# A gated RMS norm whose root is taken on a few columns: means by one-column matmuls, Sqrt once a pair of units

**Trace summary.** The page is one execution under the profiler, slowest core; times in us unless marked ns, Lnnn a source line. Parts: engine busy times, 40 slices in busy tenths (PEclk is TensorE's granted clock), DMA queues, the critical chain, the costliest instruction groups (busy, mean ns, idle before and its releaser), DMA issues.

```text
span 2331.8 us, 37840 instructions
## 1 busy us (share of the span) xinstructions
PE 1893.7 (81%) x13360; PEld 1267.3 (54%) x13360; DVE 1621.9 (70%) x3706; ACT 1304.8 (56%) x2688; POOL 619.8 (27%) x599
## 2 busy tenths in 40 slices
PE   6999775987999999858876097889998898669796
PEld 4666563445777777633453064556565577524365
DVE  6787775775677677547848956888889556648653
ACT  4666542775777777725755335666766312337632
POOL 2112002202533333423003632333343001032025
PEclk9999996998999999978988598999999898869998
DMA  4000003410000000015301000000000100164022
GB/s 189 1 1 1 1 1 101 132 59 37 1 1 1 1 1 1 1 32 168 92 1 74 0 1 1 1 1 1 1 1 1 47 8 1 39 198 126 21 66 87
DMA packets 80011, 87.39 MB, mean 37 GB/s; under 512 B 6562, under 2 KB 70099, under 8 KB 78801
## 3 DMA queue, kind: packets, MB, share of 16 engines
q1 hardware_dynamic: 78481, 82.49, 11.2%
q0 software_dynamic: 1344, 2.49, 0.4%
HBM read 54.39 MB, written 30.70 MB: 36 GB/s over the span
## 4 chain that ended last, share of the span: by engine, by line
PE 48%; DVE 30%; issue 9%; ACT 6%; POOL 4%; DMA 2%; SPq 0%; DVEq 0%; POOLq 0%; ACTq 0%
PE bank L469 42%; DVE scratch L1226 3%; DVE scratch L3049 2%; DVE scratch L3069 2%; PE bank L368 1%; PE bank L653 1%; POOL w_early L3245 1%; POOL w_early L3240 1%; DVE stats L245 1%; PE bank L693 1%; DVE scratch L721 1%; DVE w_keep L1897 1%; DVE w_early L2501 1%; PE bank L1195 1%; ACT w_keep L1312 1%
## 5 line engine op out<-in xcount | busy, mean ns | idle before, releaser
L469 PE MATMUL bank<-scratch 64*128 64x256 bf16 (+7 forms) x3056 | 336.2, 306 | 84.7 <-DMA scratch<-parts 40.6
L1226 DVE TENSOR_REDUCE scratch<-bank 128x2 f32<-128x512 f32 x384 | 245.5, 685 | 97.6 <-PE bank L469 94.9
L469 PEld LDWEIGHTS bank<-scratch 64*128 64x128 bf16 (+4 forms) x3056 | 187.5, 122 | 207.1 <-issue 70.3
L469 PE MATMUL bank<-w_keep,scratch 128*128 128x128 f32 (+4 forms) x1760 | 249.4, 334 | 44.3 <-ACT scratch L806 20.8
L1312 ACT ACTIVATE w_keep<-bank 128x512 f32<-128x512 f32 x384 | 210.8, 596 | 70.3 <-PE bank L469 64.5
L469 PEld LDWEIGHTS bank<-w_keep,scratch 128*128 128x128 f32 (+3 forms) x1760 | 186.9, 187 | 112.0 <-issue 63.1
L469 PE MATMUL bank<-XNT,w_keep 128*128 128x256 f32 (+4 forms) x800 | 237.2, 435 | 5.1 <-POOL w_keep L2135 2.9
L469 PE MATMUL bank<-w_early,scratch 64*128 64x256 f32 (+3 forms) x1152 | 165.1, 350 | 37.7 <-ACT w_early L3154 23.3
L469 PEld LDWEIGHTS bank<-XNT,w_keep 128*128 128x128 f32 x800 | 149.3, 196 | 58.1 <-issue 30.5
L469 PEld LDWEIGHTS bank<-w_early,scratch 64*128 64x128 f32 (+3 forms) x1152 | 119.6, 185 | 85.3 <-issue 31.1
L806 ACT ACTIVATE scratch<-bank,scratch 128x256 f32<-128x256 f32 x256 | 100.3, 474 | 77.0 <-DVE scratch L721 77.0
(11 more groups left out here) (453 smaller groups left out, 3940.1 us busy)
## 6 DMA issues: line engine op xcount, KB each, us to landing
scratch<-parts SPq DMA_DIRECT2D x24, 1024.0 KB, 5.3
parts<-scratch SPq DMA_DIRECT2D x192, 96.0 KB, 2.5
parts<-scratch SPq DMA_DIRECT2D x96, 64.0 KB, 2.1
w_early<-pack_l3f SPq DMA_DIRECT2D x1, 5206.0 KB, 17.1
w_keep<-pack_l2f SPq DMA_DIRECT2D x1, 2124.0 KB, 12.5
w_early<-pack_mamba SPq DMA_DIRECT2D x1, 2120.0 KB, 18.9
w_keep<-pack_l2x SPq DMA_DIRECT2D x1, 2049.0 KB, 7.8
w_keep<-taps SPq DMA_DIRECT2D x4, 512.0 KB, 5.6
```

Of the source, the lines that this page charges most:

```text
L469: return pe.matmul(out, lhsT, rhs, start=start, stop=stop, skip_group_check=True)
L1226: dve.tensor_reduce(neg[:, :, h], self.k.bank[5 - g % 2][:, :].rearrange("p (t s) -> p t s", s=S), AXX, ALU.max, negate=True).then_inc(*s. ...
```

**Old kernel.**

- time, median of 3 (lowest to highest): 2334.98 us (2333.58 to 2335.89)
- profiled execution: time, span: 2333.58 us, 2331.8 us
- mean granted TensorE clock: 0.911
- busy: PE, PEld, DVE, ACT, POOL: 1893.7, 1267.3, 1621.9, 1304.8, 619.8 us
- L1906, first and last start (within the state-space stage): 562.9 to 975.4 us
- table loads L2074, L2051: x35, x32, 1283 ns each

**Reference program.**

```python
def rmsnorm(x, w, eps=EPS):
    return x * jax.lax.rsqrt(jnp.mean(x * x, axis=-1, keepdims=True) + eps) * w

def mamba2_block(x, in_w, conv_w, conv_b, dt_bias, A_log, D, norm_w, out_w):
    zxbcdt = x @ in_w.T
    ...
    xBC = jax.nn.silu(y.transpose(0, 2, 1) + conv_b)
    ...
    dt = jax.nn.softplus(dt + dt_bias)
    A = -jnp.exp(A_log)
    ...
    y = ssd(xh * dt[..., None], A * dt, Bh, Ch, CHUNK)
    y = y + D[None, None, :, None] * xh
    y = rmsnorm(y * jax.nn.silu(z), norm_w)
    return y @ out_w.T
```

**Modification.** The sum over features becomes a matmul per half unit and feature half with the squares as weights and one column of ones as the moving side: four tokens-on-partitions columns for a pair of units, in PSUM bank 3. VectorE scales them and adds epsilon (128 x 4), ScalarE takes Sqrt in place (128 x 4), VectorE the reciprocal. Two matmuls per unit, with the column broadcast as weights and the identity as the moving side, spread it over the partitions; ScalarE copies that to SBUF. GpSimd's addition of the squares, the wide Ln and Exp and the loading of tables by hand go. A unit ends in step n - 5 instead of n - 4.

```diff
--- before.py
+++ after.py
@@ -155,7 +155,7 @@
 
     matmul = transpose = activation = tensor_tensor = tensor_scalar = scalar_tensor_tensor = tensor_copy = made
     tensor_reduce = tensor_tensor_scan = reciprocal = memset = bn_stats = bn_aggr = dma_start = then_inc = wait_ge = made
-    tensor_tensor_reduce = indirect_dma_start = preload_act_table_set = made
+    tensor_tensor_reduce = indirect_dma_start = made
 
 
 class Kernel:
@@ -1630,7 +1630,7 @@
 DT_COLS = PAIR * HALVES * H_SSM
 INNER = D_INNER // P
 SUMMED = INNER * P
-STEP_AT = 3 * P
+STEP_AT, MEAN_AT = 3 * P, 3 * P + DT_COLS
 
 
 class StateSpace:
@@ -1680,12 +1680,17 @@
         dt = self.dts[u // PAIR % 3][:, 0:DT_COLS]
         return Softplus(self.k, dt, dt, self.soft)
 
+    def roots(self, u):
+
+        n = u // PAIR % 2 * PAIR * HALVES
+        return self.k.rs[:, n:n + PAIR * HALVES]
+
 
 
     def late_bank(self, n):
 
         s, there = self.k.s, lambda u: 0 <= u < UNITS
-        uses = [("late", n - 1, s.weighed, "late"), ("root", n - 4, s.lowered, "root"), ("out", n - 4, s.added, "final"), ("off", n - 2, s.normed, "off")]
+        uses = [("late", n - 1, s.weighed, "late"), ("root", n - 5, s.lowered, "root"), ("out", n - 5, s.added, "final"), ("off", n - 2, s.normed, "off")]
         return [x for x in uses if there(x[1])]
 
     def small_bank(self, n):
@@ -1694,6 +1699,8 @@
         uses = [("g", n - 1, s.formed, "g")]
         if n % PAIR and n + 1 < UNITS:
             uses.append(("dt", n + 1, s.biased, "dt"))
+        if n % PAIR == 0:
+            uses.append(("mean", n - 4, s.vector, "mean"))
         return [x for x in uses if there(x[1])]
 
     def freed(self, pe, bank, n, kind):
@@ -1807,13 +1814,32 @@
             m = mm(pe, late[:, c * P:(c + 1) * P], self.xu[u % 2][:, c * P:(c + 1) * P], self.gm[u % 2][:, 2 * P:3 * P])
         m.then_inc(*s.summed.up("off", u))
 
+    def mean_pe(self, pe, u, j):
+
+
+        s, bank = self.k.s, self.k.bank[3]
+        pe.wait_ge(*s.flip_s.at("sq", u + j))
+        if j or u + 3 < UNITS:
+            self.freed(pe, self.small_bank, u + 4, "mean" if j else "g")
+        else:
+            self.freed(pe, self.small_bank, u + 4, "mean")
+        for t in range(HALVES):
+            at = MEAN_AT + j * HALVES + t
+            for c in range(INNER):
+                m = mm(pe, bank[:, at:at + 1], self.two(self.sq[(u + j) % 2])[:, c, t * P:(t + 1) * P], self.k.w["ones"][:, 0:1], c == 0, c == INNER - 1)
+        if j:
+            m.then_inc(*s.rolled.up("mean", u))
+
     def root_pe(self, pe, u):
 
-
-        s, bank, squares = self.k.s, self.k.bank[2], self.sq[u % 2]
-        pe.wait_ge(*s.pool.at("sq", u))
-        self.freed(pe, self.late_bank, u + 4, "root")
-        mm(pe, bank[:, S:2 * S], self.k.w["ones"], squares[:, 0:S]).then_inc(*s.spread.up("root", u))
+        s, bank, r = self.k.s, self.k.bank[2], self.roots(u)
+        if u % PAIR == 0:
+            pe.wait_ge(*s.rstd.at("rms", u))
+        self.freed(pe, self.late_bank, u + 5, "root")
+        for t in range(HALVES):
+            n = u % PAIR * HALVES + t
+            m = mm(pe, bank[:, S + t * P:S + (t + 1) * P], r[:, n:n + 1].to_broadcast([P, P]), self.k.w["ident"])
+        m.then_inc(*s.spread.up("root", u))
 
     def project_pe(self, pe, u):
         s, bank, z = self.k.s, self.k.bank[2], self.Z[u % 7]
@@ -1826,12 +1852,14 @@
 
     def pe(self, pe):
         self.steps_pe(pe, 0)
-        for n in range(UNITS + 4):
-            heads, prep, conv, proj = n - 2, n - 1, n, n - 4
+        for n in range(UNITS + 6):
+            heads, prep, conv, proj = n - 2, n - 1, n, n - 5
             there = lambda u: 0 <= u < UNITS
             if there(prep):
                 self.late_pe(pe, prep)
                 self.decay_pe(pe, prep, 0)
+            if n % PAIR == 0 and there(n - 4):
+                self.mean_pe(pe, n - 4, 0)
             if there(conv):
                 self.raw_pe(pe, conv)
             if there(prep):
@@ -1854,6 +1882,8 @@
                 self.turn_pe(pe, prep)
             if there(conv):
                 self.gate_pe(pe, conv)
+            if n % PAIR == 0 and there(n - 4):
+                self.mean_pe(pe, n - 4, 1)
 
 
 
@@ -1939,10 +1969,21 @@
         dve.wait_ge(*s.summed.at("off", u))
         dve.tensor_tensor(self.off[u % 2], self.k.bank[2][:, 0:S], self.late[u % 2][:, 0:S], ALU.mult).then_inc(*s.normed.up("off", u))
 
+    def mean_dve(self, dve, u):
+        s, n, r = self.k.s, PAIR * HALVES, self.roots(u)
+        dve.wait_ge(*s.rolled.at("mean", u))
+        if u >= 4:
+            dve.wait_ge(*s.spread.at("root", u - 3))
+        dve.tensor_scalar(r, self.k.bank[3][:, MEAN_AT:MEAN_AT + n], 1.0 / D_INNER, 1e-5, ALU.mult, ALU.add).then_inc(*s.vector.up("mean", u))
+
+    def rstd_dve(self, dve, u):
+        s, r = self.k.s, self.roots(u)
+        dve.wait_ge(*s.deviation.at("rms", u))
+        dve.reciprocal(r, r).then_inc(*s.rstd.up("rms", u))
+
     def final_dve(self, dve, u):
         s, b = self.k.s, u % B
         dve.wait_ge(*s.multiplied.at("out", u))
-        dve.wait_ge(*s.deviation.at("root", u))
         dve.tensor_tensor(self.k.XNT[:, b * S:(b + 1) * S], self.k.bank[2][:, S:2 * S], self.inverse[u % 2], ALU.mult).then_inc(*s.added.up("final", u))
 
     def dve(self, dve):
@@ -1953,10 +1994,12 @@
         soft.series_dve(dve, 0, 0, 7)
         soft.end_dve(dve, 0)
         self.decays_dve(dve, 0)
-        for n in range(UNITS + 4):
-            heads, prep, conv, proj = n - 2, n - 1, n, n - 4
+        for n in range(UNITS + 6):
+            heads, prep, conv, proj = n - 2, n - 1, n, n - 5
             there = lambda u: 0 <= u < UNITS
             soft = self.softplus(n) if n % PAIR == 0 and 2 <= n < UNITS else None
+            if n % PAIR == 1 and there(n - 5):
+                self.rstd_dve(dve, n - 5)
             if there(prep):
                 self.overlap_dve(dve, prep)
             if soft:
@@ -1987,6 +2030,8 @@
                 self.tap_dve(dve, conv, 3)
             if there(prep):
                 self.inputs_dve(dve, prep)
+            if n % PAIR == 0 and there(n - 4):
+                self.mean_dve(dve, n - 4)
 
 
 
@@ -2027,7 +2072,7 @@
         s = self.k.s
         act.wait_ge(*s.pool.at("gated", u))
         if u >= 2:
-            act.wait_ge(*s.spread.at("root", u - 2))
+            act.wait_ge(*s.rolled.at("mean", u // PAIR * PAIR - 2))
         act.activation(self.sq[u % 2], self.Z[u % 7], ACT.Square).then_inc(*s.flip_s.up("sq", u))
 
     def root_act(self, act, u):
@@ -2035,10 +2080,12 @@
         act.wait_ge(*s.spread.at("root", u))
         if u >= 2:
             act.wait_ge(*s.added.at("final", u - 2))
-        inverse = self.inverse[u % 2]
-        act.activation(inverse, self.k.bank[2][:, S:2 * S], ACT.Ln, bias=self.k.small[:, 0:1], scale=1.0 / D_INNER).then_inc(*s.lowered.up("root", u))
-        act.wait_ge(*s.lowered.at("root", u))
-        act.activation(inverse, inverse, ACT.Exp, scale=-0.5).then_inc(*s.deviation.up("root", u))
+        act.activation(self.inverse[u % 2], self.k.bank[2][:, S:2 * S], ACT.Copy).then_inc(*s.lowered.up("root", u))
+
+    def deviation_act(self, act, u):
+        s, r = self.k.s, self.roots(u)
+        act.wait_ge(*s.vector.at("mean", u))
+        act.activation(r, r, ACT.Sqrt).then_inc(*s.deviation.up("rms", u))
 
     def silu_act(self, act, u, kind):
         s, xc = self.k.s, self.xc(u)
@@ -2062,16 +2109,15 @@
 
     def act(self, act):
         s = self.k.s
-        act.preload_act_table_set("natural_log_exp_and_others")
         for layer in range(M_LAYERS):
             a = act.activation(self.negA[:, layer * H_SSM:(layer + 1) * H_SSM], self.k.w[f"m{layer}_alog"], ACT.Exp)
         a.then_inc(*s.scalar.up("A"))
         self.softplus(0).exponent_act(act, 0)
-        for n in range(UNITS + 4):
-            prep, conv, proj = n - 1, n, n - 4
+        for n in range(UNITS + 6):
+            prep, conv, proj = n - 1, n, n - 5
             there = lambda u: 0 <= u < UNITS
-            if n:
-                act.preload_act_table_set("natural_log_exp_and_others")
+            if n % PAIR == 1 and there(n - 5):
+                self.deviation_act(act, n - 5)
             if n % PAIR == 0 and 2 <= n < UNITS:
                 self.softplus(n).exponent_act(act, n)
             if there(prep):
@@ -2116,12 +2162,6 @@
         pool.wait_ge(*s.pool.at("sum", u))
         pool.tensor_tensor(z, y, z, ALU.mult).then_inc(*s.pool.up("gated", u))
 
-    def squares_pool(self, pool, u):
-
-        s, sq = self.k.s, self.sq[u % 2]
-        pool.wait_ge(*s.flip_s.at("sq", u))
-        pool.tensor_tensor(sq[:, 0:S], sq[:, 0:S], sq[:, S:2 * S], ALU.add).then_inc(*s.pool.up("sq", u))
-
     def presets_pool(self, pool):
         k, s = self.k, self.k.s
         for u in range(2):
@@ -2147,15 +2187,13 @@
     def pool(self, pool):
         self.presets_pool(pool)
         self.taps_pool(pool, 0)
-        for n in range(1, UNITS + 4):
```

(3 more changed lines are left out.)

**Outcome.** New time over old: 1.0135, so slower.

| | before | after |
|---|---|---|
| median | 2335.43 us | 2367.24 us |
| lowest to highest | 2333.58 to 2338.86 us | 2365.69 to 2369.01 us |
| ratio, 95% interval | | 1.0135 (1.0117 to 1.0152) |

The account below looks back on a forecast made before the run. TensorE was taken to set the pace in the state-space stage. Per pair 0.8 + 1.4 - 0.4, about 1.8 us, times 16 is 29 us, plus about 1 us of drain; predicted 2364 us, range 2345 to 2380 us.

Parts of the forecast that it names:

- Sqrt's table: Start of an odd step, ScalarE: Sqrt load, Sqrt and load back push the late exponential about 1.5 us; TensorE stalls about 1.4 us.
- The 0.14 us: Odd step: the late exponential ended 0.14 us before the root matmul that must wait for it, counted as spare time.
- First half of the means: Four of the eight new one-column matmuls per pair on TensorE: 0.8 us a pair, added in full.
- Second half of the means: The other four one-column matmuls, 0.8 us, nearly absorbed where TensorE waited 0.71 us for VectorE before the late matmul.
- GpSimd's addition of the squares: Softplus chain: without this 0.72 us sum beside VectorE's 16-column multiply (0.65 us), the chain shortens by about 0.4 us.
- The root itself: TensorE's root: one matmul over 256 columns (0.67 us) becomes two over 128, counted as even.
- the Copy in place of the wide Ln and Exp: ScalarE: Ln and Exp over 256 columns give way to one Copy, off the path.
- the number of pairs: State-space stage: about 1.8 us per pair was multiplied by 16 pairs, giving 29 us.
- the drain: End of the stage: one step deeper but without its wide logarithm and exponential, adding about 1 us.
- The strongest way to the other side: VectorE's chain sets the pair, means hidden, no second load, GpSimd saves 0.4 us a pair: about 2328 us; chance of faster 0.07.

**Why the prediction was right in its time, and where its terms were off.**

**Main cause: Sqrt's table, loaded where TensorE waits for the next Exp.** The prediction said that a Sqrt once a pair puts two table loads and the Sqrt ahead of the late exponential, that this exponential had only 0.14 us to spare ahead of the root matmul, and that TensorE would stall about 1.4 us a pair. The stall came, in the place given, and was 1.5 us. With the same Sqrt added to the kernel before, and nothing else, the pair of units grew from 26.96 to 28.47 us, 1.51 us, and the kernel from 2336.24 to 2357.60 us: two thirds of the 31.8 us that the change cost. With Ln and Exp of four columns in place of Sqrt in the changed kernel, which need no second load, the pair fell from 28.81 to 27.63 us and the kernel from 2367.24 to 2356.93 us. The price was nearly right because it was not read from ScalarE's share of busy time (41.54 of 52 us, over 10 us idle) but from the place: the load sits between the last Silu of one step and the first Exp of the next.

The Trainium skill, "ScalarE: Activation LUTs", section "Table sets: the hidden batching unit", says that exp and sqrt lie in different sets while ln and exp share one, and tells the author to batch calls by set. By that rule the trace agrees: an Exp behind a Sqrt had a load of 1.28 us ahead of it, an Exp behind Ln had none.

**The 0.14 us were not slack.** Predicted: 0.14 us from the end of the late exponential to the root matmul, taken off the delay of 1.5 us as time to spare. The same 0.14 to 0.15 us stand there in the changed kernel (786.36 to 786.51) and with Sqrt added to the kernel before (726.90 to 727.04), where TensorE plainly waits for the exponential: they are the time that passed from the end of the one to the start of the other in each of these kernels, however late the exponential was. In the kernel before the exponential came just when TensorE was ready: from the second decay matmul to the root's it took 0.87 us, against 0.86 us in an even step of the changed kernel, (770.66 to 771.52), where the exponential had ended 1.00 us ahead of the root and so held nothing up. So each delay of the exponential was paid in full: 1.51 us of it made the root 1.52 us later in the changed kernel, and the 0.34 us of the small Ln and Exp made it 0.33 us later. The wait of 1.36 us in the trace looks like the forecast's 1.4 us, but it is counted from the modelled end of the matmul ahead; the distances between starts give 1.52 us.

**First half of the means.** Predicted: 0.8 us a pair, in full, since TensorE never waits at the start of an even step. With these four one-column matmuls left out the changed kernel's pair was 0.84 us shorter. Right. One column is not a small matmul: four of them take 0.81 us from the first to what follows (797.72 to 798.53 in the changed kernel), as did four matmuls of four columns in the kernel before (776.21 to 777.02).

**Second half of the means.** Predicted: nearly absorbed by TensorE's wait of 0.71 us for VectorE's off product. Right: with three of the four left out the pair stayed at 28.81 us and a wait of 0.6 us for that product came back.

**GpSimd's addition of the squares.** Predicted: without it the softplus chain is 0.4 us shorter, in the even steps in which TensorE waits for that chain. With the addition put back into the changed kernel the pair was 0.48 us longer, VectorE's 128 x 16 multiply took 0.65 instead of 0.17 us, and TensorE's wait was 1.1 instead of 0.7 us. Right, a little undersized. The Trainium skill, "GPSIMD Engine Reference", section "Specifications", has the SBUF interfaces of GpSimd shared with VectorE, with contention for VectorE's instructions that have two SBUF inputs; the multiply is one of these, and the trace agrees as far as its 0.65 against 0.17 us go.

**The root itself.** Predicted: two matmuls of 128 columns cost what one of 256 did. The trace has 0.51 us from the root's start to the next matmul's in both kernels (800.27 to 800.78 before, 786.51 to 787.02 after, in odd steps). Right. And the Copy in place of the wide Ln and Exp shows no gain in the pair: 1.51 us for Sqrt, 0.84 us for the first half of the means and 0.48 us back for GpSimd's addition make 1.87 us, against 1.85 us measured. With the small Ln and Exp in place of Sqrt it is 0.33 + 0.84 - 0.48, 0.69 us, against 0.67 us measured (27.63 against 26.96 us).

**What else was wrong: the number of pairs and the drain.** The sum took 16 pairs of 1.8 us, 29 us, and 1 us of drain, which make 2365 us, next to the 2364 us given. But the roots begin only five steps in, and the last steps are drain; from the first to the last overlap operation the stage grew by 25.3 us, which is 13.7 pairs of 1.85 us. And the drain was to cost 1 us more and cost 6.3 us (21.6 against 15.3 us). The two errors, about 4 us too much and 5 us too little, nearly cancel, and the forecast of 2364 us against 2367.24 us measured owes part of its closeness to that luck.

The drain's 6.3 us can be divided by an estimate from starts in the traces. With the kernel before ended one step later and otherwise unchanged, the drain was 16.9 us at a granted clock of 1.00 throughout, against 15.3 us in the kernel before, which lost about 1.1 us to a clock of 0.50 at its last root and projection (0.9 us of it in the projection, 2.08 against 1.13 us): so a further step costs about 2.7 us. The changed kernel has both roots and both projections of its last pair at 0.50 (projections of 2.07 us) and loses about 2.7 us to it (0.9 us in each projection, 0.3 and 0.5 us in the roots), 1.6 us more than the kernel before. That leaves about 2 us for the root's way from TensorE to VectorE, ScalarE, VectorE and back, which takes 1.75 us for the last pair with nothing to hide it (1013.58 to 1015.33) and 1.65 us for the pair ahead of it (1004.47 to 1006.12). No run isolates the clock or this way.

**The strongest way to the other side** that the prediction named, 2328 us with the means hidden and no second load, failed on both conditions: the second loads came (67 table loads in the loop before, 79 after, 15 of them for Sqrt), and one half of the means was not hidden.

**What to carry to other kernels.**

Ask of a new activation function not how long it runs but which table is loaded before and after it, and at what place of the loop; a table that the neighbours use already (here Ln and Exp) may beat the shorter-looking Sqrt (here by 1.18 us a pair), and an engine with 20% idle time can still have no slack where the load goes. A short distance from a producer's end to its consumer's start is slack only if it shrinks when the producer comes later; here it stayed at 0.14 to 0.15 us, so none of it was spare. Shrinking elementwise work from 128 x 256 to 128 x 4 gained nothing where that work was off the path, while the one-column matmuls that make it possible are paid by the engine that sets the pace, except where they fall into a wait it already had. Read the steady period from one unit to the next, count the periods in which a term really acts, and treat the drain as a chain of its own.

**What the runs showed of the hardware that was not expected.**

A stall costs TensorE a little more than the wait shown: a wait of 1.35 us went with a pair 1.51 us longer, and one of 0.18 us with a root 0.33 us later. TensorE's root matmul began 0.14 to 0.15 us behind the end of the ScalarE instruction that it waited for, in four kernels: the one before, the one after, and those with Sqrt added and with the small Ln and Exp. Between two activations a table load added its 1.28 us and 0.02 to 0.04 us more: Sqrt ended at 784.67, the load began at 784.68, and the next exponential at 785.97.

The clock at the end of the stage differs from kernel to kernel. In seven of the eight it fell to 0.50 before the last write into XNT, in the kernel before after steps in which TensorE was busy 3.51 of 6 us in short bursts (982 to 988); in the kernel before ended one step later, with much the same bursts (2.68 of 4 us, 986 to 990), it stayed at 1.00. So the drains of two kernels can differ by a microsecond or two by the clock alone.
